# Edge loops of four chunks, with three of four blocks of one gather step fetched row by row

### What is the reference?

```python
def _egnn_conv(x, src, dst, edge_attr, W_msg, W_edge, W_root, b):
    msg = x[src] @ W_msg + edge_attr @ W_edge
    agg = jax.ops.segment_max(msg, dst, num_segments=x.shape[0])
    agg = jnp.where(jnp.isneginf(agg), 0.0, agg)
    return agg + x @ W_root + b

h = jnp.maximum(_layernorm(x, axis=-1), 0.0)
c1 = leaky_relu(_egnn_conv(h, src, dst, edge_attr, W1_msg, W1_edge, W1_root, b1))
c2 = leaky_relu(_egnn_conv(c1, src, dst, edge_attr, W2_msg, W2_edge, W2_root, b2))
out = x + c2
```

### What does the change do?

The edge loops run in passes of four chunks (14 per layer) instead of rounds of two. Step 3 of group 6 is fetched row by row in three of the four chunks of a pass (not in the fourth, and not in the first chunk of a layer), and gathered in the rest. `row_ids` holds three blocks of 128 row numbers, each with its own semaphores. The rows are issued in portions of 8 and 16: a pass has four phases, one a chunk, and a portion (block, first row, count) is issued either in the chunk before its block (after `await_block`) or in the block's own chunk.

```diff
...
@@ -88,10 +89,21 @@
 ROWWISE = 6
 HOT_GROUPS = [g for g in HOT if g != ROWWISE]
 BLOCKS = len(HOT_GROUPS)
-BATCH = 16
-IDS_PARTS = ((0, 72), (72, P))
-SYNC_FETCHES = (((0, 16, 0), (16, 16, 1), (32, 8, 3)), ((72, 16, 2), (88, 8, 3)))
-SCALAR_FETCHES = (((40, 8, 0), (48, 8, 0), (56, 8, 1), (64, 8, 1)), ((96, 8, 2), (104, 8, 2), (112, 8, 3), (120, 8, 3)))
+QUAD = 4
+ROW_BLOCKS = QUAD - 1
+SYNC_ROWS = (64, 64, 64)
+SYNC_FETCHES = (((0, 48, 16), (1, 0, 16), (1, 16, 16)),
+                ((1, 32, 16), (1, 48, 16), (2, 0, 16)),
+                ((2, 16, 16), (2, 32, 16), (2, 48, 16)),
+                ((0, 0, 16), (0, 16, 16), (0, 32, 16)))
+SCALAR_FETCHES = (((0, 112, 16), (1, 64, 8), (1, 72, 16), (1, 88, 8)),
+                  ((1, 96, 8), (1, 104, 16), (1, 120, 8), (2, 64, 16)),
+                  ((2, 80, 16), (2, 96, 16), (2, 112, 16)),
+                  ((0, 64, 16), (0, 80, 8), (0, 88, 16), (0, 104, 8)))
 EDGE_BANKS = (0, 1, 2, 3, 4, 0, 1, 2, 3, 4, 0, 1, 2, 3)
 HOT_TILE_BANK = 5
 
...
@@ -279,9 +291,9 @@
         meta_in = [sem("meta_in0"), sem("meta_in1")]
         ea_in = [sem("ea_in0"), sem("ea_in1")]
         gathered = [sem(f"gathered{s}") for s in range(2 * CHUNK_GROUPS)]
-        sync_rows_in = [sem(f"sync_rows_in{b}") for b in range(4)]
-        scalar_rows_in = [sem(f"scalar_rows_in{b}") for b in range(4)]
-        ids_in = [sem("ids_in0"), sem("ids_in1")]
+        sync_rows_in = [sem(f"sync_rows_in{b}") for b in range(ROW_BLOCKS)]
+        scalar_rows_in = [sem(f"scalar_rows_in{b}") for b in range(ROW_BLOCKS)]
+        ids_in = [sem(f"ids_in{b}") for b in range(ROW_BLOCKS)]
         edge_ready = sem("edge_ready")
         hot_ready = sem("hot_ready")
         hot_copied = sem("hot_copied")
@@ -325,22 +337,61 @@
                 body(i, i + first)
             body(ROUNDS - 1, first + ROUNDS - 1)
 
-        def first_round(i):
-            return isinstance(i, int) and i == 0
-        def last_round(i):
-            return isinstance(i, int) and i == ROUNDS - 1
+        def quads(eng, layer, body, after_first=None):
+            k = QUADS * layer
+            body(0, k, 0)
+            if after_first:
+                after_first()
+            body(0, k, 1)
+            with eng.Fori(1, QUADS - 1) as q:
+                body(q, q + k, 0)
+                body(q, q + k, 1)
+            body(QUADS - 1, k + QUADS - 1, 0)
+            body(QUADS - 1, k + QUADS - 1, 1)
+        def first_quad(q):
+            return isinstance(q, int) and q == 0
+        def last_quad(q):
+            return isinstance(q, int) and q == QUADS - 1
+        def wants(q, phase, b):
+            return not (b == 0 and (first_quad(q) if phase == 0 else last_quad(q)))
+        def row_block(q, odd, half):
+            b = 2 * odd + half
+            return b < ROW_BLOCKS and wants(q, b, b)
+        def ids_loads(k, layer, b):
+            return k - layer if b == 0 else k + 1
+        def await_block(eng, k, phase, b, layer):
+            m, half = 2 * k + phase // 2, phase % 2
+            if half:
+                eng.wait_ge(maxima_stored[0], 32 * (m + 1))
+            elif past(m):
+                eng.wait_ge(maxima_stored[1], 32 * m)
+            eng.nop(nofuse=True)
+            eng.wait_ge(steps_done, CHUNK * (2 * m + half) + 1)
+            eng.nop(nofuse=True)
+            eng.wait_ge(ids_in[b], 16 * ids_loads(k + 1 if b == 0 else k, layer, b))
+            eng.nop(nofuse=True)
 
         def fetch_rows(eng, fetch, landed):
 
-            first, count, part = fetch
+            b, first, count = fetch
             _, rows = nc.values_load_multi_w_load_instructions(
-                row_ids[0:1, first:first + count], engines=[eng.engine],
+                row_ids[0:1, b * P + first:b * P + first + count], engines=[eng.engine],
                 min_val=0, max_val=NODE_ROWS - 1,
                 skip_runtime_bounds_check_because="src holds node numbers, as for the indirect gathers")
             for p, row in enumerate(rows, first):
-                eng.dma_start(ring_step(ROWWISE, HOT[ROWWISE])[p:p + 1, :], y_table[bass.ds(row, 1), :]
-                              ).then_inc(landed[part], 16)
+                eng.dma_start(ring_step(b % 2 * CHUNK_GROUPS + ROWWISE, HOT[ROWWISE])[p:p + 1, :],
+                              y_table[bass.ds(row, 1), :]).then_inc(landed[b], 16)
 
         def past(n):
 
@@ -402,28 +453,32 @@
                     sp.dma_start(y_runs[:, node_cols(first, size)],
                                  y_sb[:, half, 0:size * D]).then_inc(y_stored[half], 16)
 
-            def edge_round(i, m):
+            def load_ids(q, b):
+                sp.dma_start(row_ids[0:1, b * P:(b + 1) * P],
+                             hot_src[bass.ds(QUAD * q + b, 1), 0, BLOCKS * P:HOTS * P]).then_inc(ids_in[b], 16)
+            def edge_rounds(q, k, odd):
+                layer = edges_of[0]
+                i, m = 2 * q + odd, 2 * k + odd
                 for half in range(2):
-                    if half == 0 and not first_round(i):
-                        sp.wait_ge(ids_in[1], 16 * (m - layer))
-                        sp.nop(nofuse=True)
-                        for fetch in SYNC_FETCHES[1]:
+                    phase = 2 * odd + half
+                    ahead = (phase + 1) % QUAD
+                    for fetch in SYNC_FETCHES[phase]:
+                        if fetch[0] == phase and wants(q, phase, phase):
                             fetch_rows(sp, fetch, sync_rows_in)
                     sp.wait_ge(hot_tile_ready, 2 * m + half + 2)
                     load_hot(bass.ds(2 * i + half + 2, 1), half)
-                    if not last_round(i):
-                        first, end = IDS_PARTS[half]
-                        sp.dma_start(row_ids[0:1, first:end],
-                                     hot_src[bass.ds(2 * i + 2, 1), 0, BLOCKS * P + first:BLOCKS * P + end]
-                                     ).then_inc(ids_in[half], 16)
-                    if half == 1 and not last_round(i):
-                        sp.wait_ge(maxima_stored[0], 32 * (m + 1))
-                        sp.wait_ge(steps_done, CHUNK * (2 * m + 1) + 1)
-                        sp.nop(nofuse=True)
-                        sp.wait_ge(ids_in[0], 16 * (m - layer + 1))
-                        sp.nop(nofuse=True)
-                        for fetch in SYNC_FETCHES[0]:
-                            fetch_rows(sp, fetch, sync_rows_in)
+                    if phase and not last_quad(q):
+                        load_ids(q + 1, phase - 1)
+                    if phase == 0 and first_quad(q):
+                        load_ids(0, 1)
+                        load_ids(0, 2)
+                    if ahead < ROW_BLOCKS and wants(q, phase, ahead):
+                        await_block(sp, k, phase, ahead, layer)
+                        for fetch in SYNC_FETCHES[phase]:
+                            if fetch[0] == ahead:
+                                fetch_rows(sp, fetch, sync_rows_in)
 
                     for first, end in ((0, CHUNK_FIRST), (CHUNK_FIRST, CHUNK)):
                         sp.wait_ge(steps_done, CHUNK * (2 * m + half) + end)
@@ -431,9 +486,13 @@
                                      ring_chunk(half)[:, first * D:end * D]).then_inc(maxima_stored[half], 16)
                     load_edges(bass.ds(2 * i + half + 2, 1), half)
 
+            edges_of = [0]
             for layer in range(2):
                 store_y(layer)
-                rounds(sp, layer, edge_round)
+                for half in range(2):
+                    sp.wait_ge(y_stored[half], 16 * in_half(NODES_DONE[layer], half))
+                edges_of[0] = layer
+                quads(sp, layer, edge_rounds)
             for half in range(2):
                 sp.wait_ge(maxima_stored[half], 32 * 2 * ROUNDS)
                 sp.wait_ge(meta_in[half], 16 * (2 * ROUNDS + 1))
@@ -515,7 +574,8 @@
                 for half in range(2):
                     pool.wait_ge(y_stored[half], 16 * in_half(NODES_DONE[layer], half))
 
-                def gather_round(i, m):
+                def gather_rounds(q, k, odd):
+                    m = 2 * k + odd
                     for half in range(2):
                         pool.wait_ge(meta_in[half], 16 * (m + 1))
                         if past(m):
@@ -528,7 +588,7 @@
                             for j in range(GROUP):
                                 if g in HOT_GROUPS and HOT[g] == j:
                                     continue
-                                if g == ROWWISE and HOT[g] == j and half == 0 and not first_round(i):
+                                if g == ROWWISE and HOT[g] == j and row_block(q, odd, half):
                                     continue
                                 t = g * GROUP + j
                                 pool.indirect_dma_start(
...
@@ -731,37 +791,33 @@
                 for half in range(2):
                     act.wait_ge(y_stored[half], 16 * in_half(NODES_DONE[layer], half))
 
```

(74 more changed lines are left out.)

### What did one profiled run look like?

The page is one execution under the profiler, slowest core; times in us unless marked ns, Lnnn a source line. Parts: engine busy times, 40 slices in busy tenths (PEclk is TensorE's granted clock), DMA queues, the critical chain, the costliest instruction groups (busy, mean ns, idle before and its releaser), DMA issues. The chain is left out here.

```text
span 3533.8 us, 91927 instructions
## 1 busy us (share of the span) xinstructions
PE 3315.8 (94%) x25091; PEld 2623.9 (74%) x25091; DVE 3085.8 (87%) x5373; ACT 365.7 (10%) x803; POOL 2650.6 (75%) x2813
## 2 busy tenths in 40 slices
PE   6999999999999999999699999999999999999990
PEld 5777777777777777777477777777777777777770
DVE  9999999989898889899669988998989898988982
ACT  7200000000000000000120000000000000000000
POOL 7777777777777777777767777777777777777775
PEclk9999999999999999999799999999999999999995
DMA  6334333333333333334333333334333434343333
GB/s 205 114 110 115 111 114 112 113 112 113 112 113 112 113 112 113 112 113 113 116 80 113 113 112 113 112 113 112 113 112 113 112 112 113 112 113 112 113 113 106
DMA packets 193879, 402.53 MB, mean 114 GB/s; under 512 B 83582, under 2 KB 89406, under 8 KB 193566
## 3 DMA queue, kind: packets, MB, share of 16 engines
q1 hardware_dynamic: 96158, 254.38, 19.8%
q0 software_dynamic: 90752, 146.13, 19.7%
q10 hardware_dynamic: 6912, 1.34, 0.2%
HBM read 240.14 MB, written 161.46 MB: 114 GB/s over the span
## 5 line engine op out<-in xcount | busy, mean ns | idle before, releaser
L534 POOL DMA_INDIRECT ring<-y_table,meta_sb x2634 | 2496.1, 948 | 809.8 <-issue 799.4
L1175 PE MATMUL psum<-y_parts,search_space 128*128 128x288 bf16 x21952 | 2768.2, 286 | 3.7 <-DVE search_space L885 3.7
L1175 PEld LDWEIGHTS psum<-y_parts,search_space 128*128 128x128 bf16 x21952 | 2156.7, 99 | 526.3 <-DVE search_space L885 4.0
L885 DVE TENSOR_TENSOR search_space<-psum,tile_no 128x6272 bf16<-128x6272 bf16 x448 | 1530.1, 3416 | 1.2 <-ACT tile_no L775 1.1
L987 DVE SCALAR_TENSOR_TENSOR ring<-ring,cut 128x96 f32<-128x96 f32 x3135 | 990.7, 316 | 61.8
L962 DVE TENSOR_TENSOR ring<-ring,psum 128x288 f32<-128x288 f32 (+1 forms) x784 | 386.4, 493 | 244.3 <-DMA ring<-y_table,meta_sb 208.5
L1162 PE MATMUL psum<-w_edge_sb,ea 128*128 128x288 f32 (+1 forms) x1568 | 508.9, 441 | 7.9 <-DVE y_parts L873 6.4
L751 ACT COPY y_and_h<-psum 128x288 f32<-128x288 f32 x448 | 178.8, 399 | 2564.8 <-PE psum L1175 1465.5
L1162 PEld LDWEIGHTS psum<-w_edge_sb,ea 128*128 128x128 f32 x1568 | 267.9, 190 | 107.8 <-issue 8.2
L1171 PEld LDWEIGHTS psum<-w_edge_sb,ea 128*128 128x128 f32 x896 | 167.7, 190 | 110.7 <-ACT y_and_h L751 67.1
L969 DVE TENSOR_REDUCE ring<-y_and_h 128x96 f32<-128x288 f32 x448 | 213.3, 476 | 34.0 <-ACT y_and_h L751 33.7
(11 more groups left out here) (93 smaller groups left out, 337.9 us busy)
## 6 DMA issues: line engine op xcount, KB each, us to landing
maxima<-ring SPq DMA_DIRECT2D x112, 960.0 KB
ring<-y_table ACTq DMA_DIRECT2D x3456, 0.4 KB
ring<-y_table SPq DMA_DIRECT2D x3456, 0.4 KB
ea<-ea_t SPq DMA_DIRECT2D x114, 448.0 KB
maxima<-ring SPq DMA_DIRECT2D x112, 384.0 KB
ring<-y_table,meta_sb POOLq DMA_INDIRECT x2634
hot_sb<-hot_src SPq DMA_DIRECT2D x114, 256.0 KB
y_table<-y_and_h SPq DMA_DIRECT2D x18, 240.0 KB, 2.8
```

Source lines behind the costliest of these rows:

```text
L534: pool.indirect_dma_start(out=ring_step(slot, j), out_offset=None, in_=y_table[:, :], in_offset=bass.IndirectOffsetOnAxis(ap=meta_sb[:, ha ...
L885: nc.vector.tensor_tensor(wide[:, q, :, :], hot_ids(half).bitcast(bf16)[:, q * P:(q + 1) * P].unsqueeze(1).to_broadcast((P, NODE_TILES, P) ...
L1175: last = nc.tensor.matmul(hot_bank(half, q), wide[:, q, k, :], y_parts[:, k, :, :].rearrange("p s d -> p (s d)"), start=False, stop=k == N ...
```

### How fast was the old version?

| what | value |
|---|---|
| median of 3 runs | 3542.78 us (3535.04 to 3543.86) |
| profiled execution: its own time | 3535.6 us |
| profiled execution: span in the trace | 3533.8 us |
| TensorE matmul busy | 3315.8 us (94% of the span) |
| VectorE busy | 3085.8 us (87%) |
| GpSimd busy | 2650.6 us (75%) |
| ScalarE busy | 365.7 us (10%) |
| mean granted TensorE clock | 0.977 of full speed |
| row-wise fetches | 3456 issued by SyncE, 3456 by ScalarE |

### What was expected?

The prediction took GpSimd's gathers to set the pace in both edge loops. Its sum was 28 gathers fewer at 1.25 us, -35 us, with VectorE's added stalls absorbed by its gather waits: 3508 us, range 3498 to 3526.

### What happened to the run time?

New time over old: 1.0524, so slower.

The changed kernel takes 3726.53 us (median, 3724.11 to 3729.78) against 3542.91 us before: the ratio is 1.0524, with a 95% interval of 1.0506 to 1.0542. It is slower by 184 us. In the comparisons of the experiments the kernel before was timed again, at 3534.59 and 3540.05 us, and each run's ratio is to its own. The first fence is from the page of the changed kernel: busy time, the instruction queue, the chain that ended last, and the groups that answer to the gather row and to VectorE's two waiting places.

A forecast was written before the change was run, and what follows sets the result against it.

The forecast's parts named there:

- 28 gathers fewer: GpSimd in both edge loops: 14 gathers fewer per layer, 28 in all, at 1.25 us each, a gain of 35 us.
- TensorE's room: TensorE in the edge loops: four chunks need 114.6 us against 116.3 us for 93 gathers, leaving only 1.6 us.
- SyncE's load: SyncE's row fetches: 48 a chunk instead of 32, some 22.3 us, said to fit inside a chunk of 29 us.
- the size of VectorE's stall: VectorE at the third block and fourth chunk: under 4 us per four chunks, absorbable by 7.4 us of gather waits.
- The contrary case: Edge-loop passes: ScalarE and SyncE delays make four chunks take 119 us instead of 117.5, ending near 3585 us; slower: 0.07.

### Why was the prediction wrong?

The prediction was a gain of 35 us, to 3508 us (3498 to 3526); the changed kernel took 3726.53 us, 184 us more than the kernel before.

**Main cause.** The change puts 384 row DMAs into each pass of four chunks where 256 stood, and SyncE and ScalarE issue them one after the other between work on which VectorE depends. SyncE's queue then runs through most of the pass without a pause, and ScalarE's PSUM copies wait behind portions of 16 rows. VectorE waits for both and falls behind GpSimd, which had set the pace. With half the row issues on both engines (one DMA writes one row into two partitions, so that half of these rows are left out), and all else as changed, the kernel takes 3504.28 us, 35.8 us less than the kernel before beside it (3540.05 us); with that on SyncE alone it takes 3601.79 us, on ScalarE alone 3686.56 us, and without it 3726.53 us. The chain that ended last shows the two engines in turn. In a pass of the changed kernel from the middle of layer 1 it runs from the loop's turn (4.21 us) through SyncE's queue, beginning with its register loads (SPq L388), to the landing of the third chunk's rows, then over VectorE to ScalarE's 16 rows in the fourth chunk and the copy behind them:

```profile
832.36 4.21 issue
836.65 1.15 SPq L388
...
919.40 1.49 DMA ring<-y_table
...
928.57 1.20 ACTq L388
...
936.39 0.41 ACT y_and_h L809
```

**What held: 28 gathers fewer are worth 35 us.** The prediction priced them at 1.25 us each on the engine that sets the pace. The run with half the row issues on both engines shows just this gain, 35.8 us. TensorE's room was read rightly too: its blocks need 114.6 us for four chunks, seven passes of that run's trace (201 to 1004 us) take just that, and the five after them 115.8 to 116.6 us, near the 116.3 us of 93 gathers. In the kernel before, the passes in the same part of the loop take 117.2 to 118.3 us.

**What failed first: SyncE's load.** The prediction set 22.3 us for 48 rows against a chunk of 29 us and took it to fit. The rows alone were sized well (22.6 to 22.8 us), but SyncE has more to do in a chunk, and its slack should have been read from its own waits. The list of the DMA queue's waits has it; these are SyncE's waits for the scan ahead of a store, in the kernel before and then in the changed one:

```profile
SPq L430 <- DVE ring L987: 1013.3, 171, 32.0
```

```profile
SPq L485 <- DVE ring L1050: 205.2, 72, 17.1
```

Before, these waits were 1013.3/28 = 36 us a pass, nearly all the time that SyncE had to spare (its waits for the scan ahead of rows, 122.0 us in all, are 4 us a pass more). The change adds 64 issues of 0.465 us on average (30 us), two more groups of rows with 1.7 to 1.8 us of register loads ahead of each (3.5 us), and about 4 us at the loop's turn, 37 us in all. Most of the slack is gone (205.2 us are left over the whole kernel, and 4.8 us in the pass shown below, against 33.8 us in a pass of the kernel before), and what SyncE issues last in this sequence, the third chunk's 48 rows, comes too late: they start at 896.84, 7 us into their chunk, and VectorE waits 4.25 us for them. The changed kernel's queue of SyncE, from the start of this pass:

```profile
831.84 0.35 SPq L443 DMA_DIRECT2D ea<-ea_t  x1
837.98 6.49 SPq L393 DMA_DIRECT2D ring<-y_table  x16
844.76 0.36 SPq L437 DMA_DIRECT2D hot_sb<-hot_src  x1
846.90 14.87 SPq L393 DMA_DIRECT2D ring<-y_table  x32
...
862.02 1.00 SPq L485 DMA_DIRECT2D maxima<-ring  x2
863.21 1.04 SPq L441 DMA_DIRECT2D meta_sb<-meta  x1
864.43 1.18 SPq L443 DMA_DIRECT2D ea<-ea_t  x1
867.43 14.69 SPq L393 DMA_DIRECT2D ring<-y_table  x32
...
884.87 6.44 SPq L393 DMA_DIRECT2D ring<-y_table  x16
```

Each entry begins where the one before ends, but for the register loads and the turn. The two stores of a chunk leave together (862.02, x2 in 1.00 us), where SyncE in the kernel before waited between them for the scan (x2 in 7.67 us at 736.97).

The Trainium skill (DMA: Bandwidth & Descriptors, "Issuing engines are not separate DMA queues") says that spreading DMAs over engines saves only the issue time on a sequencer, "which is usually small relative to the DMA itself". Here the issues stand one behind the other on one engine, and in sum they were not small: 0.465 us for each row of 384 bytes on SyncE, register loads between portions included, and 22.6 us for 48.

**What failed second: the size of VectorE's stall.** The prediction allowed under 4 us a pass of four chunks and set VectorE's 7.4 us of waits for gathers against it. In that same pass of the changed kernel (833.83 to 959.37) VectorE waits 5.5 us for a copy and 4.25 us for rows in the third chunk, and 5.8 us for copies in the fourth, 15.5 us together. Without these waits the pass is 110 us of VectorE's time; with them it is 125.5 us, where GpSimd's 93 gathers need 116.3 us. The prediction saw that the fourth chunk puts 16 rows ahead of a copy, but counted one such delay where there are two; the timeline of the fourth chunk one pass earlier shows both:

```profile
804.14 6.40 ACTq L393 DMA_DIRECT2D ring<-y_table  x16
810.73 0.40 ACT L809 COPY y_and_h<-psum 128x288 f32<-128x288 f32 x1 [11.30 <-issue]
811.16 0.48 DVE L1032 TENSOR_REDUCE ring<-y_and_h 128x96 f32<-128x288 f32 x1 [3.18 <-ACT y_and_h L809]
...
816.19 6.06 ACTq L393 DMA_DIRECT2D ring<-y_table  x16
822.41 0.40 ACT L809 COPY y_and_h<-psum 128x288 f32<-128x288 f32 x1 [7.17 <-issue]
822.84 0.48 DVE L1032 TENSOR_REDUCE ring<-y_and_h 128x96 f32<-128x288 f32 x1 [2.79 <-ACT y_and_h L809]
```

With SyncE's issues halved, sending ScalarE's portions of this chunk as 8, 8, 16, 16 instead of 16, 8, 16, 8 brought the kernel from 3601.79 to 3557.73 us, and the chunk from 33.0 to 29.4 us in the execution that was traced (3539.40 us).

**The contrary case was the right mechanism, too small and too unlikely.** The prediction named delays on SyncE and ScalarE as the way to a slower kernel, with passes of 119 us and 3585 us in the end, and gave slower 0.07. Most passes take 124 to 127 us.

**What was not the cause.** The four-chunk loop body with the old fetches took 3533.99 us against 3534.59 us. ScalarE's 407 us of waits for hot_sb (the row numbers for the one-hot matrices, which SyncE loads behind rows) were beside the path: with that load put ahead of the rows the time stayed at 3726.32 us. TensorE's granted clock was lower, 0.97 in the pass from 833.83 us on against 1.00 in a pass of the kernel before: it stood at full speed (2.4 GHz) but for two stretches of 3.4 us at half (1.2 GHz), around 926 and 940 us, each where TensorE had just waited for a copy of ScalarE (2.47 us to 924.89, 3.58 us to 936.84). TensorE's busy time in the pass rose from 115.3 to 118.4 us; but that is still 7 us under the pass, and with the row issues halved on both engines the clock's mean over the kernel is 0.979, as it was before the change (0.977), against 0.956.

**What stays open.** How much of the loss is SyncE's extra 4 us at the loop's turn was not tried by itself. It cost nothing where SyncE had time to spare, in the kernel with the longer loops alone and in that with half the row issues on both engines (a gap of 6.0 us). In the changed kernel it lies on the chain that ended last, and at 4.21 us in each of 24 turns it could be up to some 100 of the 184 us, an estimate from that one turn. Why the first chunk of the pass grew, from 28.2 to 32.6 us, when ScalarE's portions of the fourth were reordered was not tried either.

### What carries over to other kernels?

Work moved from the engine that sets the pace to a queue that only issues DMAs is not free because that engine shows no busy time: first read the queue's own waits over a whole pass, set all that is added against them (here issues, register loads and the loop's turn, 37 us against 36), and ask what stands in the queue behind it. Where an engine issues DMAs between steps that others wait for, the portion ahead of each step counts and not only the sum, so small portions belong ahead of the urgent steps. A large wait in the list, such as 407 us for hot_sb here, may still cost nothing.

### What did the runs show of the hardware?

A loop body of four chunks made the chip load instructions again. The page before shows 0.43 and 0.25 MB on the two instruction queues; with only the loops made longer it was 4.01 and 3.57 MB, and SyncE's gap at the loop's turn was 6.2 us (5.8 us in the changed kernel) where the gap ahead of the same 24 rows was 1.85 us before. The time did not change by it. The Trainium skill (Advanced Engine Details and Errata, "ISA Cache") gives an instruction cache of two lines of 256 instructions, with 32 KB in all except on TensorE. The transfers and the gap agree with a body that no longer fits, but no run here shows where the limit lies.

The cost of fetching row by row lies in two parts on SyncE. A portion of 16 rows was issued in 6.4 to 6.5 us, 0.40 us a row, and ahead of a portion the load of its row numbers into registers left a gap of 1.7 to 1.8 us; three portions and the two gaps between them make up the 22.6 to 22.8 us for 48 rows.
